# Deformable 3x3 convolution: six ring steps, lists for 16 blocks, a small VectorE clear per tile, and a reordered first phase

## The diff under test

The ring has six steps of three tiles in place of four. The lists and weights are kept for 16 blocks in a rotating buffer in place of all 48. After each mix VectorE clears 16 elements per partition of a buffer that nothing reads. In the first phase, the padding columns of 97 rows become a transfer of 96 rows and one of the last row in 16 pieces; the row buffer is freed ahead of the wait for the differences; a block's next load goes ahead of its table write; the last block turns all its rows before its convolution; and the selection matrix has a semaphore of its own, so that TensorE waits for it only where it uses it. The batch norm's square root moves behind the loop. Left out of the diff: semaphore counts, and the calls of the functions shown.

```diff
@@ -23,7 +23,8 @@
 TW = W + 2
 TH = H + 1
 NOFF = 3 * TAPS
-RING = 4
+RING = 6
+KEPT = 16
 CORNERS = 4
 FACTORS = 3
 WX1, WY, WX0 = range(FACTORS)
@@ -105,11 +106,12 @@
         pos_i = sb("pos_i", [P, TILES, 2 * TAPS], i32)
         base = sb("base", [P, TILES, 2 * TAPS])
         above = sb("above", [P, TILES, 2 * TAPS])
-        idx_all = sb("idx_all", [P, BLOCKS * IDX], u32)
-        wts_all = sb("wts_all", [P, BLOCKS * WTS])
+        idx_all = sb("idx_all", [P, KEPT * IDX], u32)
+        wts_all = sb("wts_all", [P, KEPT * WTS])
 
         idx_cur = [sb(f"idx_cur{i}", [P, IDX], u32) for i in range(2)]
         wts_cur = [sb(f"wts_cur{i}", [P, WTS]) for i in range(2)]
+        breath = sb("breath", [P, 9, 16])
         corners = sb("corners", [P, RING, TRI, CORNERS * C])
         val = [sb(f"val{i}", [P, TRI, C]) for i in range(2)]
         val_c = [sb(f"val_c{i}", [P, HALVES, GPIX]) for i in range(2)]
@@ -211,17 +214,21 @@
             def first_of_all(n, i):
                 return isinstance(i, int) and n == 0 and i == 0
 
-            def write_table(n, i, par):
+            def free_rows(n, i):
 
                 a = i + n * BPI
-                t = table_v[n]
-                sp.wait_ge(differed, a * DIFFS + DIFFS)
-                sp.sem_inc(let_go, 1)
                 if not first_of_all(n, i):
                     sp.wait_ge(table_written, a * 16)
                 if isinstance(i, int) and i == 1:
                     sp.wait_ge(edge_written, 16 * (n + 1))
                 sp.sem_inc(rows_free, 1)
+
+            def write_table(n, i, par):
+
+                a = i + n * BPI
+                t = table_v[n]
+                sp.wait_ge(differed, a * DIFFS + DIFFS)
+                sp.sem_inc(let_go, 1)
                 sp.dma_start(t[1:1 + W, ds(i * ROWS + 1, ROWS), :, :],
                              trow[par][:, 0:ROWS, :, :]).then_inc(table_written, 16)
                 if isinstance(i, int) and i == 0:
@@ -251,14 +258,23 @@
             def pass_block(n, m, i, par, load):
 
                 if n is not None:
+                    free_rows(n, i)
+                if m is None:
+                    at_end = isinstance(i, int) and i >= BPI - 2
+                    if at_end:
+                        write_table(n, i, par)
+                    x_free(n, i)
+                    load()
+                    if not at_end:
+                        write_table(n, i, par)
+                    return
+                if n is not None:
                     write_table(n, i, par)
-                if m is not None:
-                    store(m, i, 0)
+                store(m, i, 0)
                 if load is not None:
                     x_free(n, i)
                     load()
-                if m is not None:
-                    store(m, i, 1)
+                store(m, i, 1)
 
             def pass_image(n, m):
 
@@ -300,7 +316,9 @@
                 t = table_v[n]
                 sp.dma_start(t[1:1 + W, 0, 0, :], zeros[0:W, 0:C]).then_inc(padded, 16)
                 for col in (0, TW - 1):
-                    sp.dma_start(t[col, :, :, :].rearrange("y d c -> y (d c)"), zeros[0:TH, :]).then_inc(padded, 16)
+                    sp.dma_start(t[col, 0:H, :, :].rearrange("y d c -> y (d c)"), zeros[0:H, :]).then_inc(padded, 16)
+                    sp.dma_start(t[col, H, :, :].rearrange("d (a c) -> (d a) c", a=8),
+                                 zeros[0:16, 0:C // 8]).then_inc(padded, 16)
 
             pass_image(0, None)
             for m in range(N):
@@ -435,18 +453,21 @@
             act.sem_inc(acc_free, 1)
             act.sem_inc(carried, 1)
 
+            def early_one(a, par, first_turns=3):
+
+                for v in range(first_turns):
+                    copy_rows(a, par, v, xt_early, par * VISITS)
+                for part in range(2):
+                    shift_partials(a, part, zo_early[part])
+                for v in range(first_turns, VISITS):
+                    copy_rows(a, par, v, xt_early, par * VISITS)
+                carry_rows(a, par)
+                sigmoid(a)
+
             def early(pair):
 
                 for par in range(2):
-                    a = pair * 2 + par
-                    for v in range(3):
-                        copy_rows(a, par, v, xt_early, par * VISITS)
-                    for part in range(2):
-                        shift_partials(a, part, zo_early[part])
-                    for v in range(3, VISITS):
-                        copy_rows(a, par, v, xt_early, par * VISITS)
-                    carry_rows(a, par)
-                    sigmoid(a)
+                    early_one(pair * 2 + par, par)
 
             act.wait_ge(x_loaded[0], 32)
             nc.scalar.copy(xbuf[1][:, :, 0:2 * W], xbuf[0][:, :, PIX:PIX + 2 * W]).then_inc(carried, 1)
@@ -498,8 +521,8 @@
 
                 om_xy, om_y = om[:, :, 0:2 * TAPS], om[:, :, TAPS:2 * TAPS]
                 bx, by = base[:, :, 0:TAPS], base[:, :, TAPS:2 * TAPS]
-                wq = wts_all[:, ds(a * WTS, WTS)].rearrange("p (t q k) -> p t q k", q=FACTORS, k=TAPS)
-                idx = idx_all[:, ds(a * IDX, IDX)].rearrange("p (t k) -> p t k", k=TAPS)
+                wq = wts_all[:, ds((a & (KEPT - 1)) * WTS, WTS)].rearrange("p (t q k) -> p t q k", q=FACTORS, k=TAPS)
+                idx = idx_all[:, ds((a & (KEPT - 1)) * IDX, IDX)].rearrange("p (t k) -> p t k", k=TAPS)
                 if k == 0:
                     dve.wait_ge(z_free, a * 2 + 4)
                 else:
@@ -531,8 +554,8 @@
 
             def take_block(b, par):
 
-                nc.vector.tensor_copy(idx_cur[par][:, :], idx_all[:, ds(b * IDX, IDX)])
-                nc.vector.tensor_copy(wts_cur[par][:, :], wts_all[:, ds(b * WTS, WTS)]).then_inc(cur_ready, 1)
+                nc.vector.tensor_copy(idx_cur[par][:, :], idx_all[:, ds((b & (KEPT - 1)) * IDX, IDX)])
+                nc.vector.tensor_copy(wts_cur[par][:, :], wts_all[:, ds((b & (KEPT - 1)) * WTS, WTS)]).then_inc(cur_ready, 1)
 
             def lerp(b, par, s, j):
 
@@ -556,6 +579,10 @@
                     val[s % 2][:, j, :], corners[:, slot, j, 2 * C:3 * C], wts_cur[par][:, col:col + 1],
                     val[s % 2][:, j, :], ALU.mult, ALU.add).then_inc(mixed, 1)
 
+            def give_way(k):
+
+                nc.vector.memset(breath[:, k, :], 0.0)
+
             def stage_b(b, par, with_a, left, last):
                 for s in range(TRIPLES):
                     for j in range(TRI):
@@ -566,6 +593,7 @@
                         if left and s >= COORDS_AT and TRI * (s - COORDS_AT) + j < MATH:
                             coordinate(b + (BPI - 1), TRI * (s - COORDS_AT) + j)
                         mix(b, par, s, j)
+                        give_way((TRI * s + j) % 9)
                     if with_a and s in DIFF_AT:
                         difference(b + BPI, par, DIFF_AT.index(s))
                     if with_a and s == TAKE_AT:
@@ -583,25 +611,30 @@
             nc.vector.tensor_copy(
                 woff_c[:, :, :].rearrange("p g (x n) -> p g x n", x=3)[:, :, :, 0:NOFF],
                 vt[0][:, 0, 0:HALVES * TAPS * NOFF].rearrange("p (g x n) -> p g x n", x=3, n=NOFF)).then_inc(woff_copied, 1)
-            dve.wait_ge(loaded_small, 16 * 8)
+            dve.wait_ge(loaded_small, 16 * 7)
+
+            def early_one(a, par, first_turns=3):
+
+                for u in range(first_turns - 1):
+                    difference(a, par, u)
+                take_offsets(a, 0, zo_early[0])
+                for u in range(first_turns - 1, DIFFS):
+                    difference(a, par, u)
+                take_offsets(a, 1, zo_early[1])
+                for k in range(MATH):
+                    coordinate(a, k)
 
             def early(pair):
 
                 for par in range(2):
-                    a = pair * 2 + par
-                    difference(a, par, 0)
-                    difference(a, par, 1)
-                    take_offsets(a, 0, zo_early[0])
-                    difference(a, par, 2)
-                    difference(a, par, 3)
-                    take_offsets(a, 1, zo_early[1])
-                    for k in range(MATH):
-                        coordinate(a, k)
+                    early_one(pair * 2 + par, par)
 
             nc.vector.tensor_tensor(grid[:, :, :], grid[:, :, :],
                                     boff[:, :].unsqueeze(1).broadcast_to([P, TILES, NOFF]), ALU.add).then_inc(gridded, 1)
             dve.wait_ge(gridded, 1)
             early(0)
+            with dve.Fori(1, BPI // 2 - 1) as pair:
+                early(pair)
 
             steps = [0]
 
@@ -739,18 +772,19 @@
                                              woff_raw[:, half * P:(half + 1) * P, k], ident[0:NOFF, 0:NOFF])
             mm.then_inc(woff_done, 1)
             pe.wait_ge(woff_copied, 1)
-            pe.wait_ge(loaded_small, 16 * 8)
-
-            def early(a, par):
+
+            def early(a, par, first_turns=3):
 
                 await_rows(a, par)
```

(32 more changed lines are left out.)

## The program it belongs to

```python
om = _conv3x3(x, w_off) + b_off[None, :, None, None]
off_x = om[:, 0:K]
off_y = om[:, K:2 * K]
mask = jax.nn.sigmoid(om[:, 2 * K:3 * K])
...
sy = off_y + ky[None, :, None, None] + gy[None]
sx = off_x + kx[None, :, None, None] + gx[None]
val = jax.vmap(_bilinear_sample)(x, sy, sx)
val = val * mask[:, None]
out = jnp.einsum('nckhw,ock->nohw', val, w.reshape(COUT, CIN, K))
inv = gamma * jax.lax.rsqrt(var + EPS)
out = out * inv[None, :, None, None] + (beta - mean * inv)[None, :, None, None]
return jax.nn.relu(out)
```

## Where the time went without the edit

| what | value |
|---|---|
| median of 3 runs | 4156.93 us (4152.72 to 4163.57) |
| profiled execution | 4136.43 us, span 4134.6 us |
| PE, DVE, ACT, POOL busy | 87%, 76%, 54%, 68% |
| DMA bytes, mean rate | 1518.53 MB, 367 GB/s |
| gathers (software queue), share of the DMA engines | 84.3% |
| chain that ended last | issue 32%, DMA 31%, POOL 14%, DVE 11%, PE 7% |

### One profiled run, no edit

The page is one execution under the profiler, slowest core; times in us unless marked ns, Lnnn a source line. Parts: engine busy times, 40 slices in busy tenths (PEclk is TensorE's granted clock), DMA queues, the critical chain, the costliest instruction groups (busy, mean ns, idle before and its releaser), DMA issues.

```text
span 4134.6 us, 61192 instructions
## 1 busy us (share of the span) xinstructions
PE 3604.7 (87%) x14742; PEld 2254.1 (55%) x14742; DVE 3146.5 (76%) x6059; ACT 2246.6 (54%) x4295; POOL 2808.5 (68%) x2600
## 2 busy tenths in 40 slices
PE   4868989899889888999888989988989888888888
PEld 2545555555555555555555555555556555555555
DVE  1357778778777777888777877877778888888787
ACT  2445555555555555555555555555555555555555
POOL 0037767777777677777777777777767777777775
PEclk7889999999999999999999999999999999999999
DMA  3479999999999999999999999999999999999998
GB/s 110 146 268 388 388 357 386 381 386 393 368 381 386 390 358 370 396 390 377 398 370 388 371 375 382 393 348 390 381 385 387 403 407 410 373 375 410 376 409 340
DMA packets 456923, 1518.53 MB, mean 367 GB/s; under 512 B 49057, under 2 KB 74657, under 8 KB 456361
## 3 DMA queue, kind: packets, MB, share of 16 engines
q0 software_dynamic: 373248, 1359.12, 84.3%
q1 hardware_dynamic: 83396, 156.98, 11.1%
HBM read 1399.51 MB, written 115.62 MB: 366 GB/s over the span
## 4 chain that ended last, share of the span: by engine, by line
issue 32%; DMA 31%; POOL 14%; DVE 11%; PE 7%; ACT 2%; SPq 2%; POOLq 1%; DVEq 0%; ACTq 0%
DMA corners<-corner_table,idx_cur 31%; POOL corners L338 14%; DVE corners L546 5%; DVE val L555 5%; PE acc L698 3%; PE zo L654 1%; PE acc L654 1%; POOLq L336 1%; PE vt L687 1%; SPq L303 1%; SPq L301 1%; DVE trow L494 1%; PE xt L654 1%; ACT val L385 0%; ACT val_c L392 0%
## 5 line engine op out<-in xcount | busy, mean ns | idle before, releaser
L338 POOL DMA_INDIRECT corners<-corner_table,idx_cur x2592 | 2806.6, 1083 | 1303.6 <-issue 1006.2
L546 DVE SCALAR_TENSOR_TENSOR corners<-corners,wts_cur 128x512 f32<-128x512 f32 x2592 | 1942.4, 749 | 756.7 <-DMA corners<-corner_table,idx_cur 510.8
L698 PE MATMUL acc<-val_c,w_cko 128*128 128x384 f32 x6912 | 2472.2, 503 | 3.8 <-ACT val_c L392 3.8
L385 ACT ACTIVATE val<-corners,wts_cur 128x256 f32<-128x256 f32 x2592 | 1246.0, 507 | 921.9 <-DVE corners L546 864.1
L698 PEld LDWEIGHTS acc<-val_c,w_cko 128*128 128x128 f32 x6912 | 1301.2, 198 | 757.0 <-issue 94.2
L555 DVE SCALAR_TENSOR_TENSOR val<-corners,wts_cur,val 128x256 f32<-128x256 f32 x2592 | 1238.9, 478 | 34.4 <-ACT val L385 34.1
L687 PE MATMUL vt<-ident,val 128*128 128x128 f32 x5184 | 840.9, 284 | 440.8 <-DVE val L555 438.2
L687 PEld LDWEIGHTS vt<-ident,val 128*128 128x128 f32 x5184 | 608.9, 143 | 798.5 <-DVE val L555 575.7
L392 ACT COPY val_c<-vt 128x768 f32<-128x768 f32 x864 | 689.9, 799 | 644.5 <-PE vt L687 643.0
L654 PE MATMUL zo<-xbuf,woff_c 128*96 128x384 f32 x576 | 227.5, 518 | 0.0
L654 PE MATMUL xt<-xbuf,woff_c 128*96 128x384 f32 x432 | 174.9, 487 | 0.0
(11 more groups left out here) (66 smaller groups left out, 712.0 us busy)
## 6 DMA issues: line engine op xcount, KB each, us to landing
corner_table<-trow SPq DMA_DIRECT2D x48, 1536.0 KB, 11.1
corners<-corner_table,idx_cur POOLq DMA_INDIRECT x2592, 9.4
out<-out_sb SPq DMA_DIRECT2D x96, 384.0 KB, 8.0
xbuf<-in_x SPq DMA_DIRECT2D x80, 384.0 KB, 7.8
xbuf<-in_x SPq DMA_DIRECT2D x4, 864.0 KB
xbuf<-in_x SPq DMA_DIRECT2D x4, 672.0 KB, 8.8
corners<-in_L_conv_w SPq DMA_DIRECT2D x2, 1152.0 KB, 8.8
corner_table<-zeros SPq DMA_DIRECT2D x8, 194.0 KB
```

The costliest lines, as they stand in the source:

```text
L338: nc.gpsimd.indirect_dma_start(out=corners[:, slot, j, :], out_offset=None, in_=tables[m], in_offset=bass.IndirectOffsetOnAxis(ap=idx_cur[ ...
L385: nc.scalar.activation(val[s % 2][:, j, :], corners[:, slot, j, 0:C], ACT.Copy, scale=wts_cur[par][:, col:col + 1]).then_inc(product, 1)
L546: nc.vector.scalar_tensor_tensor(rows[:, :, 0, :], rows[:, :, 1, :], wts_cur[par][:, col:col + 1], rows[:, :, 0, :], ALU.mult, ALU.add).th ...
L698: mm = nc.tensor.matmul(acc[oh][:, 0:GPIX], w_cko[:, half * TAPS + tap, oh * P:(oh + 1) * P], val_c[s % 2][:, half, :], start=(tap == 0 an ...
```

## Expected

The sync queue bounds the stretch up to the first gathers; then the ring-slot loop, with DMA almost full (0.99). 4157 - 66 (first phase) - 105 (ring) = 3986, say 3985 us; range 3890 to 4080 us.

## On the chip

New time over old: 0.9455, so faster.

The changed kernel took 3929.5 us (median of 4 runs, 3925.99 to 3930.09) against 4154.83 us for the kernel before on the same chip: a ratio of 0.9455, 95% interval 0.9436 to 0.9474. The span of the profiled execution fell from 4134.6 to 3927.4 us, by 207.2 us. The profiled execution of before was 18 us under the median of its runs, so the two traces account for 207 of the 225 us.

The account below looks back on a forecast made before the run.

Parts of the forecast that it names:

- The first phase: Up to the first gathers, limited by the sync queue: padding and reordering changes together return 66 us, all on the path.
- the padding columns: First phase, sync queue: splitting 97-row transfers returns the row copy's 36.93 us wait, plus some 9 us from earlier loads.
- the guess of 20 us for the reordering: First phase: freeing the row buffer before the differences and turning the last block's rows first shortens the chain about 20 us.
- The ring: Steady stretch: two more steps let gathers run ahead through table-write bursts, reaching 395 GB/s from 381 while listing, worth 105 us.
- The clear: VectorE, per tile: adds at most 0.16 us, giving 1.36 us against a period of 1.53, so VectorE stays under the limit.
- DMA is almost full: Steady stretch: DMA share is 0.99, so not all of the GpSimd and VectorE waiting is counted as gain.
- The shorter list buffers cost nothing: List buffers: shortening them was claimed to add no time.
- The slower way: Steady stretch: DMA saturated, deeper ring useless, half the clears (207 us) on the landing-to-release loop; near 4300 us; slower 0.05.

## Looking back

### Why the prediction was right in direction and range, and short by 55 us

The main cause of the gain is the ring's depth. With four steps in place of six, and all else as changed, the kernel took 4030.9 us against 3929.5 us, and its rate while lists are made fell from 397 to 383 GB/s. With the clear left out of both, it took 4063.3 us against 3933.8 us. The second cause is the padding: with the 97-row columns put back alone it took 3976.7 us. Of the 55 us that the forecast of 3985 us was short, 6.5 lie in the first phase and 30 in the steady stretch of the traces; most of the rest is that the profiled execution of before, against which these two are read, was 18 us quicker than the median.

- **The first phase, 66 us forecast, 72.5 us measured.** The forecast gave 46 us to the padding columns, which held the sync queue and with it the second block's row copy. With the old columns alone put back, the first gather moved by 46.7 us and the time by 47.2 us. That 97 rows run on one DMA engine was read from 7 us for 194 KB; no run shows the engines themselves. The Trainium skill, page "DMA: Bandwidth & Descriptors", section "Why a DMA increments its semaphore by 16 and not by 1", says that a transfer goes over the largest number of engines up to 16 that divides the slowest dimension, other than 1, of both of its sides. By that rule 97 rows go to one engine and 96 to sixteen; the traces agree as far as they go, with two issues in 7.96 us at 97 rows and 0.50 us for one at 96. Against the guess of 20 us for the reordering, all other changes of the first phase together gave 25.8 us, by difference.
- **The ring, 105 us forecast, 134.7 us measured for the whole steady stretch.** This is the term that was mis-sized. The mechanism fits the one forecast: slots are held through the following tiles' lerps, and two more steps let gathers run ahead; that they bridge the bursts of the table writes, no run took apart. The landing (from a gather's issue to its end) grew from 9.4 to 17.1 us, so the gathers in flight went, by estimate, from 6.3 to 11.8 of 12 and 18 slots. The step that was too small took the 395 GB/s of the last stretch, where no lists are made any more, as the rate to be reached. That stretch still ran on four steps; with six, 397 to 401 GB/s were reached. By the forecast's formula, 1944 gathers at 1.531 us each and 397 GB/s in place of 381 give 1944 x 1.531 x (1 - 381/397) = 120 us, and the last image added 8 us that the forecast left out. The 134.7 us also hold what the clear gives: by the runs with four and with six steps the ring alone was worth 101 us with the clear and 129 us without it, to either side of the 105 us forecast.
- **The clear, forecast as a harmless cost of at most 0.16 us a tile.** It takes 0.072 us, so the bound held, but the step missed that it helps. With six steps and the clear left out, GpSimd's issue of a gather takes 1089 ns in place of 1056, 85 us in all, and the longest issue 12.15 us in place of 2.82. With four ring steps the clear is worth 32 us. With six it is worth about 4 us, with overlapping intervals: with the clear GpSimd waits 77 us longer between gathers.
- **"DMA is almost full".** Right, but not all that bounds the kernel now. With a quarter of the gathered bytes left out the DMA share fell to 0.88 and landings to 5.1 us, and the kernel took 3963.6 us, longer than with all bytes: GpSimd then issued without a wait, at 1.143 us and a gap of 0.30 us each. In the changed kernel its issue and gap are 1.36 us, some 6% below the mean period of 1.444 us, so GpSimd stands close behind the DMA engines.
- **The shorter list buffers cost nothing.** Borne out as far as the spread lets one see: with four steps and no clear, GpSimd's time after the first gather was 3865.9 us, against 3854.8 us before. That kernel also frees the row buffer earlier, and the two were not priced apart.
- **The slower way** (a truly saturated DMA and half of the clears on the loop, 4300 us) did not happen: the rate rose, and no part of the clear was seen as a loss.

### What to carry to other kernels

A DMA share of 0.99 is no proof that the rate is at its ceiling: here 381 GB/s stood at 0.99, and 397 GB/s, with more slots, at 1.01. Put the landing time over the period and compare with the slots: here some 6 of 12 were in flight, by estimate, and six more slots raised the rate by 4% while the landing time nearly doubled. Look at the row count of small transfers that hold a queue, and before lightening one resource, look at how close the next one stands: two changes that each help alone, the deeper ring and the small clear, gave 129 and 32 us here, and 134 us together.

### What the runs showed that was not expected

The issue of a gather on GpSimd depends on what VectorE does at that moment. It takes 0.94 us where VectorE waits for its first landing. Beside a busy VectorE most issues take little more and a few take far more: with six steps and no clear one took 12.15 us, beside VectorE operations that followed each other without a pause, while with the clear none took more than 2.82 us. The small clear changed the mean from 1089 to 1056 ns. With a quarter of the gathered bytes left out, and the clear in place, the mean was 1143 ns and some issues took over 5 us again, so the clear does not always prevent them. That a phase between the two engines is behind this was not tested. The Trainium skill, page "SBUF — State Buffer", section "Who interferes with whom", says that a VectorE instruction with two SBUF inputs contends with a GpSimd instruction that reads SBUF, not with one that only writes it. The lerp and the mix have two such inputs, the gather reads its indices there, and the lengthened issues agree with it, but no run here took those inputs away, so the cause stays open.
